# A quantised feed-forward on one core: fused multiply-maximum over magnitudes, second operand left in PSUM, context keys and values made earlier

**Profiler page.** The page is one execution under the profiler, slowest core; times in us unless marked ns, Lnnn a source line. Parts: engine busy times, 40 slices in busy tenths (PEclk is TensorE's granted clock), DMA queues, the critical chain, the costliest instruction groups (busy, mean ns, idle before and its releaser), DMA issues.

```text
span 395.8 us, 8714 instructions
## 1 busy us (share of the span) xinstructions
PE 336.9 (85%) x3651; PEld 196.2 (50%) x3651; DVE 286.3 (72%) x432; ACT 203.7 (51%) x333; POOL 84.6 (21%) x78
## 2 busy tenths in 40 slices
PE   5276799999997899999999878974789999999783
PEld 1021233333332578888889653431224677777531
DVE  2879678798999777666677534588845778988375
ACT  2987857688997423223322253596252445554320
POOL 3102345365655073000000000000004223230000
PEclk9768699999999999999999898995596999999899
DMA  5930000026978510000000000000000022200001
GB/s 170 397 128 0 1 1 2 0 28 90 186 124 143 205 78 2 3 2 4 2 2 3 2 2 0 1 2 0 0 0 0 10 35 37 39 2 3 3 0 53
DMA packets 31608, 17.39 MB, mean 44 GB/s; under 512 B 26321, under 2 KB 28625, under 8 KB 31442
## 3 DMA queue, kind: packets, MB, share of 16 engines
q1 hardware_dynamic: 31570, 16.84, 17.5%
HBM read 11.59 MB, written 5.24 MB: 43 GB/s over the span
## 4 chain that ended last, share of the span: by engine, by line
PE 61%; DVE 17%; ACT 13%; issue 6%; DMA 1%; POOL 1%; DVEq 0%; SPq 0%; ACTq 0%; POOLq 0%
PE psum L450 54%; PE psum L788 3%; PE psum L632 2%; PE psum L599 2%; ACT logg L964 2%; DVE arena_b L1436 2%; ACT arena_b L1163 2%; DVE small L1574 1%; ACT arena_b L1021 1%; ACT psum L1017 1%; ACT arena_b L1007 1%; ACT psum L1012 1%; DVE arena_b L1620 1%; ACT arena_b L1001 1%; DMA const<-in_const 1%
## 5 line engine op out<-in xcount | busy, mean ns | idle before, releaser
L1257 POOL TENSOR_TENSOR arena_a<-arena_a,arena_b 128x1024 f32<-128x1024 f32 x15 | 31.8, 2121 | 64.4 <-DVE arena_b L1410 64.4
L450 PE MATMUL psum<-xw,const 128*128 128x512 f32 x52 | 33.5, 779 | 8.5 <-DVE arena_b L1630 5.8
L1422 DVE TENSOR_TENSOR_SCAN arena_a<-arena_b,psum 128x512 f32<-128x512 f32 x32 | 37.4, 1207 | 0.4
L450 PE MATMUL psum<-arena_b 64*64 64x9 f32 (+2 forms) x804 | 36.5, 287 | 1.3 <-DVE arena_b L1603 0.8
L450 PE MATMUL psum<-arena_a,xw 128*128 128x128 f32 x256 | 33.7, 288 | 2.2 <-ACT arena_a L1066 2.2
L450 PE MATMUL psum<-arena_a 64*64 64x64 f32 (+2 forms) x1088 | 33.2, 243 | 0.3 <-DVE xn L1338 0.3
L450 PEld LDWEIGHTS psum<-arena_a,xw 128*128 128x128 f32 x256 | 31.5, 200 | 3.6 <-ACT arena_a L1066 2.7
L450 PEld LDWEIGHTS psum<-arena_a 64*64 64x64 f32 (+1 forms) x1088 | 21.5, 138 | 18.4 <-issue 10.7
L1292 POOL MEMSET arena_b<- 128x16 f32 x4 | 0.3, 128 | 140.3 <-DVE x L1640 140.3
L450 PE MATMUL psum<-xc,logg 128*128 128x512 f32 x32 | 19.8, 704 | 10.2 <-DVE sq L1396 10.2
L450 PE MATMUL psum<-xn,logg 128*128 128x512 f32 x32 | 19.1, 679 | 8.7 <-DVE arena_b L1436 8.7
(11 more groups left out here) (228 smaller groups left out, 701.9 us busy)
## 6 DMA issues: line engine op xcount, KB each, us to landing
g_scratch<-arena_a SPq DMA_DIRECT2D x64, 64.0 KB, 2.3
logg<-in_rkvo SPq DMA_DIRECT2D x8, 256.0 KB, 4.3
xw<-in_xw SPq DMA_DIRECT2D x1, 2048.0 KB, 10.6
logg<-g_scratch SPq DMA_DIRECT2D x2, 1024.0 KB, 5.8
logg<-g_scratch SPq DMA_DIRECT2D x1, 2048.0 KB, 8.0
ffn_w<-in_ffn SPq DMA_DIRECT2D x1, 576.0 KB, 11.6
x<-in_xT SPq DMA_DIRECT2D x2, 256.0 KB, 3.7
arena_a<-in_ctxT SPq DMA_DIRECT2D x1, 512.0 KB, 6.2
```

Source lines behind the costliest of these rows:

```text
L450: return nc.tensor.matmul(o, l, r, start=start, stop=stop, **kw)
L1257: g.tensor_tensor(two, two, pairs[n % 3][:, :, HALF + 1:], ALU.add).then_inc(s.ab_done, 1)
L1422: return v_.tensor_tensor_scan(sums[n % 3][:, i * HALF:(i + 1) * HALF], pairs[n % 3][:, i, 0:HALF], scan_mask, 0.0, ALU.add, ALU.mult)
```

**Old kernel.**

| what | value |
|---|---|
| runs shown | 393.08, 396.21, 397.24 us; median 396.21 |
| the profiled execution | 397.67 us, span 395.8 us |
| busy, share of the span | PE 336.9 us (85%), DVE 286.3 (72%), ACT 203.7 (51%), POOL 84.6 (21%) |
| mean granted clock of TensorE | 0.929 |
| the feed-forward, from the normalised x to the sum in x | about 243.9 to 291.9 us of the span |

**Reference program.**

```
def act_qdq(x):                                     # one scale for the whole tensor
    scale = max(max(|x|) / 32767, 1e-12)
    return clip(round(x / scale), -32768, 32767) * scale
x    = act_qdq(x)
up   = act_qdq(x @ dequant(w_up).T)                 # 128 -> 384
gate = act_qdq(x @ dequant(w_gate).T)
sig  = clip(round(sigmoid(gate) * 65536), 0, 65535) / 65536
gate = act_qdq(gate * sig)
o    = act_qdq(gate * up)
return o @ dequant(w_down).T                        # 384 -> 128
...
k = ctx @ Wk ; v = ctx @ Wv                         # last cross attention: independent of x
```

**Change tried.** On VectorE a product and its maximum become one instruction, `tensor_tensor_reduce` (multiply, then maximum, into `accum_out`). It takes no magnitudes, so ScalarE makes magnitudes first (`Abs`) as 16-bit integers: `gate_abs`, `up_abs`, `gate2_abs`. The fused instruction's elementwise output of the gate product is kept (in `up`'s place) and scaled by ScalarE to `gate2_abs`; the signed values are made later from `sig_q`, `gate_q` and the scale. `up` is not copied to SBUF any more: VectorE takes the maximum of each PSUM bank, and ScalarE reads the banks twice, for `up_abs` and for `up_q`. The final products come as rounded integers (`o_q`) from one VectorE instruction per bank, and ScalarE copies each to f32. In a scale, `f_amax` is raised before `per` is computed, and one fused instruction over the 128 spread maxima takes the place of L1585 and L1586. `scale_of` splits into `scale_sent` and `scale_found`, and for scale 2 the gate product of piece 0 stands between them. Half 1 of the scaled x moves wholly to ScalarE. The keys and values of the context are made within the third layer norm, in banks free there; one unread product stays before `spread_max(0)` where there were three. `spread_max(1)` moves from behind the third to behind the first up product.

```
+            def context_keys(h):
+
+                pe.wait_ge(s.l1_in, 16)
+                pe.wait_ge(s.ln_ln if h else s.ln_xc, 5)
+                mm(half(pC if h else pA, 0), l1w[:, 4 * P:5 * P], half(ctx_all, h)).then_inc(s.kv_psum, 1)
+
+            def context_values():
+
+                for t in range(TILES):
+                    for b in range(2):
+                        for sl in range(2):
+                            at = t * P + 64 * b
+                            last = mm(pB[64 * sl:64 * sl + 64, at:at + 64], ctx_all[:, at:at + 64],
+                                      l1w[:, 5 * P + 64 * sl:5 * P + 64 * sl + 64])
+                last.then_inc(s.kv_psum, 1)
+
             pe.wait_ge(s.w_done, 1)
             ln_var(2, 0)
             x_out_transposed(TILES - 1, 1)
+            context_keys(0)
             x_wo(TILES - 1, 1)
 
 
             pe.wait_ge(s.x2_done, TILES)
             ln_mean(2, 1)
+            context_keys(1)
             ln_var(2, 1)
+            context_values()
...
-            keep_running(3)
+            keep_running(1)
             spread_max(0)
             keep_running(2)
+            pe.wait_ge(s.kv_done, 3)
...
-                        pe.wait_ge(s.fx1_done, 1)
+                        pe.wait_ge(s.fx1_done, 2)
...
-                    if k and j == 2:
+                    if k and j == 0:
                         spread_max(1)
...
-            context_keys()
+            spread_max(2)
+            pe.wait_ge(s.f_rec, 3)
             keep_running(1)
-            spread_max(2)
-            context_values()
-            pe.wait_ge(s.f_mid, 1)
-            keep_running(2)
             spread_max(3)
-            pe.wait_ge(s.f_mid, 3)
+            pe.wait_ge(s.f_rec, 4)
             keep_running(2)
             spread_max(4)
             keep_running(1)
+            pe.wait_ge(s.up_q, 2)
...
+            def keys_kept(h):
+                act.wait_ge(s.kv_psum, h + 1)
+                nc.scalar.activation(half(k1_ctx, h), half(pC if h else pA, 0), ACT.Copy).then_inc(s.kv_done, 1)
+
+            keys_kept(0)
             ln_square(2, 1)
+            keys_kept(1)
             ln_rstd(2, 1)
 
 
             nc.scalar.preload_act_table_set("sigmoid_and_others")
+            act.wait_ge(s.kv_psum, 3)
+            nc.scalar.activation(v1_ctx.rearrange("p t b c d -> p (t b c) d")[:, :, 0:8],
+                                 pB[:, :].rearrange("p (n d) -> p n d", d=8), ACT.Copy).then_inc(s.kv_done, 1)
...
-            act.wait_ge(s.fx_big, 2)
+            act.wait_ge(s.f_rec, 1)
+            nc.scalar.activation(half(fx, 1), half(xn, 1), ACT.Identity, scale=small[:, 13:14], bias=der[:, 29:30])\
+                .then_inc(s.fx1_done, 1)
+            act.wait_ge(s.fx1_done, 1)
             nc.scalar.activation(half(fx, 1), half(fx, 1), ACT.Identity, bias=der[:, 30:31]).then_inc(s.fx1_done, 1)
             banks = [half(pA, 0), half(pA, 1), half(pB, 0), half(pB, 1), half(pC, 0), half(pC, 1)]
-            for k in range(2):
-                for j in range(2 * HID):
-                    if k:
-                        act.wait_ge(s.h_psum, 2 * HID + j + 1)
-                    else:
-                        act.wait_ge(s.g_max, j + 1)
-                    nc.scalar.activation(half((gate, up)[k], j), banks[j], ACT.Copy).then_inc(s.h_done, 1)
+            for j in range(2 * HID):
+                act.wait_ge(s.g_max, j + 1)
+                nc.scalar.activation(half(gate, j), banks[j], ACT.Copy).then_inc(s.h_done, 1)
             for i in range(2):
                 act.wait_ge(s.gate_q, 1 + i)
                 nc.scalar.activation(piece(sig, i), piece(gate_q, i), ACT.Sigmoid, scale=small[:, 21:22])\
                     .then_inc(s.h_sig, 1)
-                act.wait_ge(s.h_sig, 1 + i)
-                nc.scalar.activation(piece(sig_q, i), piece(sig, i), ACT.Copy, scale=65536.0).then_inc(s.sig_q, 1)
-
+            act.wait_ge(s.h_sig, 2)
+            nc.scalar.activation(piece(sig_q, 1), piece(sig, 1), ACT.Copy, scale=65536.0).then_inc(s.sig_q, 1)
+            for i in range(2):
+                nc.scalar.activation(piece(gate_abs, i), piece(gate_q, i), ACT.Abs).then_inc(s.abs_done, 1)
             act.wait_ge(s.f_rec, 3)
-            nc.scalar.activation(up_q, up, ACT.Identity, scale=small[:, 33:34]).then_inc(s.up_q, 1)
+            for j in range(2 * HID):
+                last = nc.scalar.activation(half(up_abs, j), banks[j], ACT.Abs, scale=small[:, 33:34])
+            last.then_inc(s.abs_done, 1)
+            act.wait_ge(s.f_rec, 4)
+            for i in range(2):
+                nc.scalar.activation(piece(gate2_abs, i), piece(up, i), ACT.Copy, scale=small[:, 43:44]).then_inc(s.abs_done, 1)
+            for j in range(2 * HID):
+                last = nc.scalar.activation(half(up_q, j), banks[j], ACT.Identity, scale=small[:, 33:34])
+                if j % HID == HID - 1:
+                    last.then_inc(s.up_q, 1)
             nc.scalar.preload_act_table_set(TABLES)
-            act.wait_ge(s.kv_psum, 1)
-            nc.scalar.activation(k1_ctx, pB[:, :], ACT.Copy).then_inc(s.kv_done, 1)
-            act.wait_ge(s.kv_psum, 2)
-            nc.scalar.activation(v1_ctx.rearrange("p t b c d -> p (t b c) d")[:, :, 0:8],
-                                 pC[:, :].rearrange("p (n d) -> p n d", d=8), ACT.Copy).then_inc(s.kv_done, 1)
-            act.wait_ge(s.f_rec, 4)
-            nc.scalar.activation(piece(gate2_q, 1), piece(gate, 1), ACT.Identity, scale=small[:, 43:44]).then_inc(s.gate2_q, 1)
-            act.wait_ge(s.f_rec, 5)
-            for j in range(HID, 2 * HID):
-                nc.scalar.activation(half(gate, j), half(sig, j), ACT.Identity, scale=small[:, 53:54], bias=der[:, 29:30])\
-                    .then_inc(s.o1_big, 1)
-            for j in range(HID):
-                act.wait_ge(s.o1_big, j + 1)
-                nc.scalar.activation(half(gate, HID + j), half(gate, HID + j), ACT.Identity, bias=der[:, 30:31])\
-                    .then_inc(s.h_o1, 1)
+            for j in range(2 * HID):
+                act.wait_ge(s.o_q, j + 1)
+                nc.scalar.activation(half(gate, j), half(o_q, j), ACT.Copy).then_inc(s.h_o, 1)
...
-            def scale_of(n, parts, factor):
-
-
-                inv, sc, rec, use, per = (small[:, 10 * n + i:10 * n + i + 1] for i in (10, 11, 12, 13, 14))
-                if parts > 1:
-                    link(v_.tensor_reduce(small[:, 0:1], small[:, 1:1 + parts], axis=AX.X, op=ALU.max))
-                v_.tensor_scalar(per, factor, 1.0 / QMAX16, None, ALU.mult).then_inc(s.f_amax, 1)
-                dve.wait_ge(s.f_amax, n + 1)
+            def scale_columns(n):
+                return (small[:, 10 * n + i:10 * n + i + 1] for i in (11, 12, 13, 14))
+
+            def scale_sent(n, parts, factor):
+
+
+                _, _, _, per = scale_columns(n)
+                v_.tensor_reduce(small[:, 0:1], small[:, 1:1 + parts], axis=AX.X, op=ALU.max).then_inc(s.f_amax, 1)
+                link(v_.tensor_scalar(per, factor, 1.0 / QMAX16, None, ALU.mult))
+
+            def scale_found(n, factor):
+
+                sc, rec, use, per = scale_columns(n)
                 dve.wait_ge(s.f_bc, n + 1)
-                link(v_.tensor_reduce(inv, pD[:, 512:640], axis=AX.X, op=ALU.max))
-                link(v_.tensor_scalar(sc, inv, per, 1e-12, ALU.mult, ALU.max))
+                link(v_.tensor_tensor_reduce(spread, pD[:, 512:640], per.to_broadcast([P, P]), 1.0, 1e-12, ALU.mult, ALU.max,
+                                             accum_out=sc))
                 link(v_.reciprocal(rec, sc))
                 v_.tensor_scalar(use, rec, factor, None, ALU.mult).then_inc(s.f_rec, 1)
                 dve.wait_ge(s.f_rec, n + 1)
                 return sc, use
+
+            def scale_of(n, parts, factor):
+                scale_sent(n, parts, factor)
+                return scale_found(n, factor)
...
-            for h in range(2):
-                v_.tensor_scalar(half(fx, h), half(xn, h), use, MAGIC, ALU.mult, ALU.add).then_inc(s.fx_big, 1)
-            dve.wait_ge(s.fx_big, 1)
+            link(v_.tensor_scalar(half(fx, 0), half(xn, 0), use, MAGIC, ALU.mult, ALU.add))
...
-            dve.wait_ge(s.h_done, 2 * HID)
             for i in range(2):
+                dve.wait_ge(s.h_done, HID * (i + 1))
                 v_.tensor_scalar(piece(gate_q, i), piece(gate, i), use, None, ALU.mult).then_inc(s.gate_q, 1)
-            dve.wait_ge(s.h_done, 4 * HID)
-            link(amax(up))
-            s_up, use = scale_of(2, 1, s_x16)
+            for j in range(2 * HID):
+                dve.wait_ge(s.h_psum, 2 * HID + j + 1)
+                amax(banks[j], 1 + j).then_inc(s.g_max, 1)
+                if j == 1:
+                    dve.wait_ge(s.h_sig, 1)
+                    v_.tensor_scalar(piece(sig_q, 0), piece(sig, 0), 65536.0, 65535.0, ALU.mult, ALU.min).then_inc(s.sig_q0, 1)
+            dve.wait_ge(s.g_max, 4 * HID)
+            scale_sent(2, 2 * HID, s_x16)
```

(68 more changed lines are left out.)

19 lines of the change are left out of this document (3 added, 16 removed).

**After the run.** Change in run time: -1.5%.

The kernel after the change takes **388.89 us** (median of 16 runs, 386.97 to 392.21), against 395.70 for the kernel before (16 runs, 392.10 to 398.43). The ratio is 0.9853, with a 95% interval of 0.9823 to 0.9882: a gain of 5.8 us, 4.7 to 7.0; the means of the two sets of runs lie 5.8 us apart, the medians 6.8. The forecast was 390.2, in a range of 387 to 396, from a gain of 6.0.

What follows compares the result with a forecast made beforehand. VectorE was taken to bound the middle feed-forward stages, TensorE the first and last. Gains of 0.74 + 1.49 + 2.85 + 2.41 less 1.47 made 6.0 us off the median 396.21: 390.2 us, range 387 to 396.

Steps and rivals of the forecast that it cites:

- F: One fused gate multiply-and-maximum over 1,536 columns on VectorE: taken as 1.85 us, between 1.75 and 3.30.
- The first, third and fourth rivals: Fused instruction at scan's pace: 396.6 (11 in 100); unfused: 396.5 (4 in 100); three steps per element: 403 (7 in 100).
- Stage A: Up to the first gate product: gain 0.74 us.
- Stage B: From the first gate product to `gate_q`: gain 1.49 us, of which 1.15 from asking for scale 1's broadcast earlier.
- Stage C: From `gate_q` to the fourth scale, bound by VectorE: 16.68 us becomes 13.83, gain 2.85.
- Stage D: From the fourth to the fifth scale, bound by VectorE: 10.17 us becomes 7.76, gain 2.41.
- Stage E: From the fifth scale to the sum in x: 7.21 us becomes 8.68, loss 1.47, down products waiting for VectorE.
- The layer norm: Context keys and values moved there: taken as 0; a higher clock through the variance could give 0.5 us.
- The second rival: Context's values late at the broadcast of scale 0, 2.1 us at worst: 392.3 us; 12 in 100.

Runs made afterwards that it cites:

- experiment 1: Changed kernel with its four large fused instructions each split into a product and a maximum; 396.24 us, ratio 1.0029 to the kernel before.
- experiment 2: Kernel before with only the broadcast of scale 1 moved from behind the third to behind the first up product; one execution, 395.16 us.
- experiment 3: Changed kernel with more unread products in TensorE's waits from the third scale on; 388.98 us, ratio 0.9840 to the kernel before.
- experiment 7: Changed kernel with half of piece 1's signed gate values computed in the wait for the broadcast of scale 4; 388.74 us, ratio 0.9872.
- experiment 5: Changed kernel with the second key product moved behind the variance of half 1 and one unread product fewer; one execution, 391.5 us.
- experiment 6: Changed kernel with the 64 small instructions for the context's values issued twice; one execution, 391.58 us.
- version 8: Changed kernel with added unread products, half of piece 1's signed gate values in scale 4's wait, first magnitudes before second sigmoid; 386.04, 384.98, 389.08 us.

**Why the prediction was right.**

**The main term, F.** Forecast 1.85 between 1.75 and 3.30, measured 1.76; experiment 1 shows that it is the change's whole gain. The next instruction starts 1.68 us after it where it does not need the maximum and 1.80 where it does; behind a plain maximum before, these are 1.67 and 1.79. The small form over 128 columns took 0.29, where I had put 0.40. The first, third and fourth rivals fall with it. The Vector Engine (DVE) Microarchitecture Reference of the Trainium skill, section 7, states half throughput, with two sources in SBUF that are not bf16, for the form `S2S2D2_STT`, not for every two-source instruction as the prediction has it. Taken as half the pace of the plain product, as there, the trace does not agree: 1,536 columns of 16-bit integers took 1.76 us, and the accumulator's read-out is a row of 0.08. The trace calls the instruction CUSTOM_DVE_ANT_0; whether the page's sentence is meant for it, no run here shows.

**Stage A**, forecast 0.74, measured 0.65 (from the start of the layer norm's scaling of half 1 to the first gate product, 5.30 to 4.65). **Stage B**, forecast 1.49, measured 1.54; right in size, but not separable as I put it (experiment 2).

**Stage C**, forecast 13.83, measured 13.30. Terms: the fused products 0.22 shorter, two scales' arithmetic 0.78 instead of 0.88 (a trip's end to the factor's first use, 244.59 to 245.37), 0.14 each in `gate_q` and the small columns, 0.1 in the rest, against one wait of 0.26 for the first `Abs`. That one I had called tight, 6.9 against 7.2; ScalarE had it after 7.0, nearly as forecast, but VectorE was ready for it after 6.85. **Stage D**, forecast 7.76, measured 7.39, for the same reasons.

**Stage E** is the term that was mis-sized: forecast 8.68, a loss of 1.47; measured 9.31, a loss of 2.10, and 10.23 in another execution of the same kernel. The step that was off is the overlap: I took VectorE for the bound, and the low clock of the first three products as mostly waited out. It was not: TensorE ran without a gap from 276.49, at 0.50 up to 278.4 and at 0.68 to 280.4, and the first three took what VectorE's 1.81 should have hidden. Rows of TensorE alone, after:

```profile
276.40:278.40 2.00, 1.91 (x3) 0.50 0.03 8
278.40:280.40 2.00, 2.00 (x5) 0.68 0.00 0
280.40:282.40 2.00, 2.00 (x6) 1.00 0.00 0
```

Experiment 3 gives the other side: with the clock up, VectorE binds and the stage is 8.94; experiment 7 shows that taking work off VectorE alone does nothing.

The reason that I gave for the low clock, less time between scale 4 and the products, was wrong. From the broadcast to the first down product it was 2.93 us before (282.79 to 285.72) and is 3.28 (273.21 to 276.49). What differs is where TensorE idles. Before, two unread products waited for VectorE's products (`f_mid`, 3) and ran without a gap into the broadcast and one more unread product; TensorE was busy from 279.21 to 285.29, and the clock was at 0.50 up to 285.2 and at 1.00 behind it. The change lets them wait for the fourth factor instead (`f_rec`, 4), so they stand at the start of the stage, and TensorE idles for 1.87 us behind them. Its timeline before, then after:

```profile
279.21 3.78 PE L450 MATMUL psum<-xw,const 128*128 128x512 f32 x4 [5.79 <-DVE arena_b L1630]
282.79 0.80 PE L450 MATMUL psum<-const,small 128*128 128x128 f32 x2
283.38 1.91 PE L450 MATMUL psum<-xw,const 128*128 128x512 f32 x2
```

```profile
267.57 3.78 PE L451 MATMUL psum<-xw,const 128*128 128x512 f32 x4 [0.95 <-DVE small L1601]
273.21 0.79 PE L451 MATMUL psum<-const,small 128*128 128x128 f32 x2 [1.87 <-DVE small L1591]
273.80 1.92 PE L451 MATMUL psum<-xw,const 128*128 128x512 f32 x2
```

That more work in these waits brings the clock up, experiment 3 shows; no run changes this order alone.

**The layer norm**, forecast 0 with 0.5 as a bound: 0.42 gained (4.37 to 3.95), by the clock (experiment 5), as I had named for it. **The second rival**, values late at scale 0, did not occur: the trip was 0.64. Its price at half speed never applied, since the stretch ran at 1.00 and the 64 instructions took 2.09; experiment 6 leaves 0.75 us of cover.

The sum of the five is 6.25, with the layer norm 6.67, against 6.0 forecast: C and D gave 0.90 more than I had put, E took 0.63 more, A and B together gave 0.04 less. That the sum comes so near is in part luck, since these misses have opposite signs. The median is 1.3 under the forecast: 0.5 of it because the forecast started from 396.21, the median of three runs, where that of 16 is 395.70, and 0.8 because the medians lie 6.8 apart and not 6.0. Neither is more than chance can give: the two samples of the changed kernel have medians 0.2 apart, the three of version 8 up to 4.1.

**What to carry to other kernels.**

Where a maximum of a product gates a serial chain, price the fused instruction by the product alone and look for what must be made non-negative, and by which engine, to use it. Take a saving ahead of a wait only after reading what is late next: the same step cut a wait by 1.15 us in one kernel and lost 0.6 in the other. When a change moves TensorE's unread products, look where its last idle time before the next real products will lie, and price the first of these at the low clock. Compare executions by the length of the changed stretch, since the whole time here moves by more than most single steps are worth.

**What the runs showed of the hardware.**

- A fused multiply and maximum over two 16-bit integer operands took 1.76 us for 1,536 columns, and over 128 f32 columns from PSUM 0.29, as a plain maximum does. Reading the result out adds a row of 0.08, and the next instruction starts no later than behind a plain maximum (1.68 or 1.80 us against 1.67 or 1.79).
- The same six down products took 5.42 us in the kernel before, 5.79 in version 8, 6.97 and 7.88 in two executions of the changed kernel, and 8.40 in experiments 5 and 6. In the first two the clock was 1.00 throughout; in the others it was 0.50 for the first 2 us at least, and in experiments 5 and 6 for the first 6.
- With one product of 1.0 us put behind a variance instead of ahead of it, the clock in that stretch was 0.53 and not 1.00, and the layer norm's step was 0.95 us longer (experiment 5, one execution).
- The same file of version 8 had medians of 386.04, 384.98 and 389.08 us with a feed-forward equal to 0.02 us.
